# Input statistics at the head of the transposed-score loop, output additions behind the normalisation, transposes two banks later

**Profile.** One profiled execution on the slowest core, in us unless ns is written; L12 is line 12 of the kernel. 1 busy time (PEld: TensorE's weight loads), 2 busy tenths in 40 slices (PEclk: granted clock), 3 DMA queues, 4 the chain that ended last, 5 costly groups with the idle time before them and its releaser, 6 DMA issues. The chain is left out here.

```text
span 1796.8 us, 58969 instructions
## 1 busy us (share of the span) xinstructions
PE 1668.0 (93%) x22405; PEld 1226.1 (68%) x22405; DVE 1345.0 (75%) x2969; ACT 1170.1 (65%) x2209; POOL 923.0 (51%) x828
## 2 busy tenths in 40 slices
PE   1689999999999999999999999999999999999985
PEld 1457677777777767777777776777777777677664
DVE  3767888777788877788877778887777888777652
ACT  0457766667776666676666677666667766666743
POOL 5335555455555545555544555554555555455333
PEclk9789999999999999999999999999999999999988
DMA  2332223443223333322334332233433223432220
GB/s 64 95 97 67 77 77 107 107 108 85 76 81 85 108 107 97 89 78 75 96 108 108 96 81 78 79 101 107 108 85 81 80 80 108 107 106 75 58 65 24
DMA packets 265072, 157.70 MB, mean 88 GB/s; under 512 B 16034, under 2 KB 264611, under 8 KB 264868
## 3 DMA queue, kind: packets, MB, share of 16 engines
q1 hardware_dynamic: 264868, 154.47, 31.9%
HBM read 35.40 MB, written 16.78 MB: 29 GB/s over the span
## 5 line engine op out<-in xcount | busy, mean ns | idle before, releaser
L577 ACT ACTIVATE prob<-bank_s 128x512 f32<-128x512 f32 x512 | 304.9, 595 | 124.1 <-PE bank_s L989 120.5
L410 POOL TENSOR_TENSOR parts<-rest,parts 128x512 bf16<-128x512 f32 x128 | 150.0, 1172 | 315.5 <-ACT parts L517 315.5
L989 PEld LDWEIGHTS bank_s<-q_st,k_st 99*128 99x128 bf16 (+1 forms) x4096 | 188.6, 100 | 80.4 <-issue 27.5
L989 PE MATMUL bank_s<-q_st,k_st 99*128 99x64 bf16 (+1 forms) x4096 | 207.4, 194 | 0.0
L983 PE MATMUL bank_s<-mask_b,ident_b 128*128 128x512 bf16 x512 | 199.6, 390 | 4.3 <-DMA q_st<-neg_p 4.3
L446 ACT ACTIVATE v_own<-bank_p 128x256 f32<-128x256 f32 x128 | 48.3, 377 | 222.2 <-PE bank_p L907 221.4
L400 POOL TENSOR_SCALAR x_in<-x_in,mv,rstd 128x256 f32<-128x256 f32 x128 | 189.9, 1491 | 5.8 <-POOL rstd L392 5.8
L457 ACT ACTIVATE sq<-qk 128x512 f32<-128x512 f32 x128 | 151.2, 1181 | 52.0 <-DVE qk L664 52.0
L685 DVE TENSOR_REDUCE smax<-bank_o 128x4 f32<-128x512 f32 x256 | 166.8, 683 | 4.4 <-PE bank_o L967 4.4
L685 DVE TENSOR_REDUCE smax<-bank_s 128x4 f32<-128x512 f32 x256 | 166.4, 680 | 4.6 <-PE bank_s L967 4.6
L355 POOL TENSOR_TENSOR gate<-gate,rest 128x512 f32<-128x512 f32 x64 | 80.0, 1269 | 149.4 <-ACT rest L484 149.4
(11 more groups left out here) (132 smaller groups left out, 4416.3 us busy)
## 6 DMA issues: line engine op xcount, KB each, us to landing
q_st<-parts SPq DMA_DIRECT2D x384, 128.0 KB, 2.5
k_st<-parts SPq DMA_DIRECT2D x384, 128.0 KB, 2.5
x_in<-x SPq DMA_DIRECT2D x32, 512.0 KB, 4.0
x<-x SPq DMA_DIRECT2D x32, 512.0 KB, 3.8
out<-x SPq DMA_DIRECT2D x32, 512.0 KB, 3.0
q_st<-neg_p SPq DMA_DIRECT2D x96, 16.0 KB, 2.1
xT<-wqkT SPq DMA_DIRECT2D x1, 512.0 KB
w_v<-wvT SPq DMA_DIRECT2D x1, 256.0 KB
```

The costliest lines, as they stand in the source:

```text
L410: nc.gpsimd.tensor_tensor(parts[:, 2, :, P * t:P * t + P], rest[t % 2][:, :, :], parts[:, 1, :, P * t:P * t + P], ALU.subtract)\
L577: nc.scalar.activation(prob[n % 3][:, :, :].rearrange("p h q -> p (h q)"), bank_s[n % 2][:, :], ACT.Exp).then_inc(prob_ready, 1)
L989: last = nc.tensor.matmul(dst[P - (hi - lo):P, WINDOW * j:WINDOW * j + WINDOW], k[0:ROWS, h, lo:hi], q[0:ROWS, h, WINDOW * i:hi], start=Fa ...
```

**Timings so far.**

- median of 3 runs: 1796.91 us
- profiled execution: 1798.65 us, span 1796.8 us, granted TensorE clock 0.982
- TensorE matmuls (PE) busy: 1668.0 us, 93%
- VectorE (DVE) busy: 1345.0 us, 75%
- ScalarE (ACT) busy: 1170.1 us, 65%
- GpSimd (POOL) busy: 923.0 us, 51%
- first transpose of `x_in` in two neighbouring bodies: 860.50 us and 913.28 us, 52.8 us apart

**Computes.**

```python
h = layernorm(x)                              # per token, over 256 channels
q, k = rmsnorm(h @ wq.T + bq) * qn, rmsnorm(h @ wk.T + bk) * kn   # per head of 16
v = h @ wv.T + bv
s = (q @ k.T) * 16 ** -0.5                    # per head; key <= query, less than 64 apart
x = x + softmax(s) @ v @ wo.T + bo
h = layernorm(x)
xr = mu_r * h + (1 - mu_r) * previous_token(h)
xk = mu_k * h + (1 - mu_k) * previous_token(h)
x = x + sigmoid(xr @ W_r.T) * (square(relu(xk @ W_k.T)) @ W_v.T)
```

**Patch.** The statistics of the input (`stats_1`, `aggregate`) leave the first loop of VectorE and stand before bank 0 of the second. Pool's normalisation of the input, which needs them, is woven in pairs between the four `part_2` steps. Pool's output additions wait until VectorE has written all of `xn2`. TensorE's transposes of `xn2` stand behind bank 3 of the first loop where they stood behind bank 1.

```diff
--- before.py
+++ after.py
@@ -360,6 +360,25 @@
                 nc.gpsimd.tensor_tensor(xk_lo[:, k, :], xk[:, k, :], xk_hi[:, k, :].bitcast(FP32),
                                         ALU.subtract).then_inc(xk_lo_ready, 1)
 
+            def normalise(e, t):
+
+                if t == 0:
+                    count = held(pool, e.after(1, 1))
+                    pool.wait_ge(dve_consts, 1)
+                    pool.wait_ge(ln1_rstd, count)
+                nc.gpsimd.tensor_scalar(x_in[:, t, :], x_in[:, t, :], mv1[:, t, 0:1], rstd1[:, t:t + 1],
+                                        ALU.subtract, ALU.mult).then_inc(xn1_ready, 1)
+
+            def part_2(s, f, t):
+
+                if t % 2 == 0:
+                    if past(count := s.after_half(STACK_LOADS, STACK_LOADS)):
+                        pool.wait_ge(stack_loaded[s.parity][t // 2], count)
+                pool.wait_ge(rest_ready, f.after(TILES, t + 1))
+                pool.wait_ge(part1_ready, f.after(TILES, t + 1))
+                nc.gpsimd.tensor_tensor(parts[:, 2, :, P * t:P * t + P], rest[t % 2][:, :, :],
+                                        parts[:, 1, :, P * t:P * t + P], ALU.subtract).then_inc(part2_ready, 1)
+
             def output(g, t):
 
                 pool.wait_ge(kvr_ready, g.after(TILES, t + 1))
@@ -390,27 +409,12 @@
                     nc.gpsimd.tensor_scalar(rstd1[:, :], mv1[:, :, 1], LN_EPS, None, ALU.add).then_inc(ln1_eps, 1)
                     pool.wait_ge(ln1_eps, e.after(1, 1))
                     nc.gpsimd.tensor_tensor(rstd1[:, :], rstd1[:, :], minus_half[:, :], ALU.pow).then_inc(ln1_rstd, 1)
-                if lead:
-
-                    for t in range(TILES):
-                        if t == 0:
-                            count = held(pool, e.after(1, 1))
-                            pool.wait_ge(dve_consts, 1)
-                            pool.wait_ge(ln1_rstd, count)
-                        nc.gpsimd.tensor_scalar(x_in[:, t, :], x_in[:, t, :], mv1[:, t, 0:1], rstd1[:, t:t + 1],
-                                                ALU.subtract, ALU.mult).then_inc(xn1_ready, 1)
-                if front:
-                    for t in range(TILES):
-
-                        if t % 2 == 0:
-                            if past(count := s.after_half(STACK_LOADS, STACK_LOADS)):
-                                pool.wait_ge(stack_loaded[s.parity][t // 2], count)
-                        pool.wait_ge(rest_ready, f.after(TILES, t + 1))
-                        pool.wait_ge(part1_ready, f.after(TILES, t + 1))
-                        nc.gpsimd.tensor_tensor(parts[:, 2, :, P * t:P * t + P], rest[t % 2][:, :, :],
-                                                parts[:, 1, :, P * t:P * t + P], ALU.subtract)\
-                            .then_inc(part2_ready, 1)
-
+                for t in range(TILES):
+                    if front:
+                        part_2(s, f, t)
+                    if lead and t % 2 == 0:
+                        normalise(e, t)
+                        normalise(e, t + 1)
                 if lead:
                     for k in range(KT):
 
@@ -426,6 +430,9 @@
                     pool.wait_ge(ln2_eps, s.after(1, 1))
                     nc.gpsimd.tensor_tensor(rstd2[:, :], rstd2[:, :], minus_half[:, :], ALU.pow).then_inc(ln2_rstd, 1)
                 if ffn:
+
+                    if attend:
+                        pool.wait_ge(xn2_ready, s.after(TILES, TILES))
                     for t in range(TILES):
                         output(g, t)
 
@@ -811,10 +818,6 @@
                     if front and n in QK_AT:
                         sum_squares(f, QK_AT.index(n))
                         clip(f, QK_AT.index(n) + 1)
-                    if lead and n in V_AT:
-                        stats_1(e, 2 * V_AT.index(n))
-                if lead:
-                    aggregate(st1, mv1, e, ln1_stats, ln1_mv)
                 if front:
                     sum_squares(f, TILES - 2)
                     clip(f, TILES - 1)
@@ -851,6 +854,10 @@
                 for n in range(BANKS):
 
                     t = n // 4
+                    if lead and n == 0:
+                        stats_1(e, 0)
+                        stats_1(e, 2)
+                        aggregate(st1, mv1, e, ln1_stats, ln1_mv)
                     if front and n in SPLIT_AT:
                         less_part_0(f, g, SPLIT_AT.index(n), ffn)
                     if attend and n % 4 == 3:
@@ -1061,7 +1068,7 @@
                         if n % (BANKS // 2) == 0:
                             pe.wait_ge(stack_loaded[s.parity][2 * n // BANKS], s.after_half(STACK_LOADS, STACK_LOADS))
                         scores_a(s, n)
-                    if ffn and n == 1:
+                    if ffn and n == 3:
                         pe.wait_ge(xn2_ready, g.after(TILES, TILES))
 
                         if front:
```

**Outcome.** Faster: a run takes 2.5% less time than it did.

The changed kernel takes 1751.76 us (median of 4 runs, 1750.15 to 1755.1) against 1796.72 us for the kernel before (now the median of 4 runs, 1796.06 to 1797.23): a ratio of 0.9751, 95% interval 0.9740 to 0.9763. That is 45 us less.

The account below looks back on a forecast made before the run. TensorE was taken to bound the body, with one recurring wait before the transposes of xn2. From 1797 us, 44 us won and 3 us charged gave 1756 us, range 1746 to 1780.

Parts of the forecast that it names:

- one wait per sequence: TensorE before the transposes of xn2, waiting for VectorE's normalisation: 44 us over 29 waits to win, about 1.5 us per sequence.
- Pool's output additions wait for VectorE's normalisation: In a steady body, normalisations fall from 3.01 us towards 1.38 us, bringing xn2 forward by 1.6 us, more than TensorE's 1.37 us idle.
- further cover: First loop: two more banks of scores ahead of TensorE's transposes of xn2 help hide the wait; no separate size given.
- VectorE's relief from the statistics: First loop: statistics leaving it relieve VectorE by about 1.5 us, so its maxima can follow TensorE's earlier start.
- The price that was charged: Second loop's head: two pairs of statistics, 1.48 us, before VectorE's first subtraction; charged 0.1 us per sequence, 3 us.
- it now gets there earlier: Second loop's head: VectorE should arrive earlier, since Pool's normalisation no longer runs beside its RMS steps; no size given.

**Why the prediction was right.**

**What bounds the body.** The prediction said that TensorE runs without gaps but for one wait per sequence, in front of the transposes of the second layer norm's output, and that taking this wait away would shorten the kernel by about 44 us. That is what happened: 1796.72 us became 1751.76 us, TensorE's waits for that normalisation fell from 49.2 to 5.0 us, and a steady body lost 1.46 us (52.67 to 51.21 us), all of it in the stretch that holds the wait. Because every later stretch was already as long as TensorE's own work, the earlier start was carried to the end of the body undiminished; in a steady body TensorE is now busy for all of its 51.21 us.

**What took the wait away.** The main cause of the gain is that Pool's output additions wait for VectorE's normalisation. Side by side, the four normalisations took 3.01 us; with the additions held back they take 1.38 us. With that wait as the only change the kernel took 1751.61 us, the whole gain, and with the whole change but for that wait it took 1780.61 us. Pool sits idle for 1.5 us for it, which costs nothing: behind the additions it still waits 1.65 us for ScalarE before its next work.

The Trainium skill, "SBUF — State Buffer", section "Who interferes with whom", says that VectorE and GpSimd share one pair of memory ports as an exclusive lock, that a `tensor_scalar` whose operands meet certain conditions can enter a mode that takes it, and that of the two the one which issues first keeps it for its whole instruction. Whether this normalisation ran in such a mode, no run here shows. The trace agrees as to who paid: Pool's additions started first (869.26 against 869.32) and took 2.92 us where they take 2.79 us alone, while the normalisation took 1.63 us longer. Whether it is a lock or a division of bandwidth, no run here tells apart.

**The two other parts.** The prediction counted the later place of the transposes as further cover, and VectorE's relief from the statistics as what lets its maxima follow the earlier start. Neither was needed. With the transposes two banks later as the only change the kernel took 1776.00 us, with 0.50 us of the wait left in a body; on top of the held-back additions the later place adds nothing (1751.61 us without it and without the statistics' move, 1751.76 us with both), because the normalised tile is then ready 0.06 us before TensorE comes for it at the old place, behind the second bank. With the statistics moved alone the kernel took 1797.51 us, ratio 1.0002.

**The price that was charged.** The prediction took 0.1 us per sequence, 3 us in all, for the statistics that now stand before VectorE's first subtraction in the second loop. This was the mis-sized term: the second loop is 25.98 us long before and after, so the statistics cost nothing there. The prediction counted 1.48 us of work and left out the aggregation behind the statistics (0.37 us); together they take 1.70 us, from 877.25 to 878.95 us. Against that stand 0.53 us for which VectorE had been idle at this place, and 0.78 us by which it now gets there earlier, as the prediction expected without giving a size: its scaling of q and k ends 8.20 us behind TensorE's first ffn_k matmul, where it was 8.98. So the subtraction starts 0.30 us later, and the half microsecond that its result used to lie ready before ScalarE took it swallows that (0.55 us before, 0.26 us now).

**The sum.** 1756 us were forecast, 41 us less; 1751.76 were measured, 45 us less. The prediction put the win at 44 us, which is all the waits but the longest, of 5.0 us. That this came out so close is in part luck: one more of the 29 waits it kept, of 4.0 us, lies in the tail of the program, and the waits of the bodies with a full pipeline add up to 40.1 us. Between TensorE's transposes of the input in the first and in the last of these bodies, 29 bodies on, the profiled executions differ by 42.2 us (1531.26 against 1489.05 us), of which the wait is 40.1.

The ends make up the rest of the 47.3 us between the two spans: 7.0 us less in the tail, 1.9 us more at the head. In the tail the two last waits for the normalisation stay but shrink, from 9.1 to 5.0 us together, and a stall without a releaser at the loop's exit is 0.3 us where it was 3.1. That stall comes and goes: it was 2.8 us with the held-back additions alone, in a kernel just as fast. Other terms of the tail go both ways: a wait for Pool grew from 9.5 to 12.0 us, and the same 1397 matmuls were busy 109.5 us where it was 112.5, at a granted clock of 0.92 where it was 0.89. At the head TensorE's wait for Pool's normalisation of the input, which now comes later, grew from 8.9 to 14.6 us, and other terms there took most of this back.

**What to carry to other kernels.**

When a wait of the bounding engine ends on an instruction that takes longer in the steady state than in the first body of the same program, look at what the neighbouring engine does in those microseconds: here 3.01 against 1.38 us betrayed Pool's additions, which had all the time in the world. Ordering the work that nobody waits for behind the work that somebody waits for costs one semaphore wait and gave all of the 45 us. Moving the consumer later treats the same wait from its other end: alone it gave 21 us, and once the wait is gone it is worth nothing, so count the two as alternatives and not as a sum. Taking work off the producer's engine behind the instruction that is waited for left the wait where it was (48.4 of 49.2 us) and gave nothing.

**What the runs showed of the hardware.**

VectorE's instructions do not all suffer alike beside Pool. In the kernel before, VectorE's RMS steps (the arithmetic of the rmsnorm of q and k) ran beside Pool's normalisation of the input; in the changed kernel they don't. The clip of the projected q and k out of a PSUM bank, the scaling of q and k, and two RMS steps, as groups over the whole span (busy us, mean ns of one | idle before), first before, then after:

```profile
L664 DVE TENSOR_SCALAR qk<-bank_p 128x512 f32<-128x512 f32 x128 | 87.7, 685 | 23.6 <-PE bank_p L923 16.1
...
L849 DVE TENSOR_TENSOR qk<-qk,rms_r 128x512 f32<-128x512 f32 x128 | 85.7, 731 | 1.1
...
L794 DVE SCALAR_TENSOR_TENSOR rms_r<-rms_w,rms_r 128x128 f32<-128x128 f32 x32 | 16.2, 508 | 1.1
L785 DVE SCALAR_TENSOR_TENSOR rms_r<-rms_w,rms_r 128x128 f32<-128x128 f32 x32 | 16.2, 508 | 1.1
```

```profile
L671 DVE TENSOR_SCALAR qk<-bank_p 128x512 f32<-128x512 f32 x128 | 87.9, 686 | 29.6 <-PE bank_p L930 24.1
...
L852 DVE TENSOR_TENSOR qk<-qk,rms_r 128x512 f32<-128x512 f32 x128 | 79.9, 686 | 1.2
...
L801 DVE SCALAR_TENSOR_TENSOR rms_r<-rms_w,rms_r 128x128 f32<-128x128 f32 x32 | 9.4, 292 | 1.1
L792 DVE SCALAR_TENSOR_TENSOR rms_r<-rms_w,rms_r 128x128 f32<-128x128 f32 x32 | 9.3, 292 | 1.1
```

The means over the span, 508 against 292 ns and 731 against 686 ns, take in bodies at the ends without Pool's work beside them; in the steady body that starts at 867.36 us the two RMS steps took 0.54 and 0.53 us. They touch other tiles than Pool does, so it is not a matter of the tile. Nor does the kind of instruction settle it: in the same body the step between them (L791, started at 893.89 us), a SCALAR_TENSOR_TENSOR of the same shape that also reads two tiles in SBUF, took 0.29 us while Pool was busy too. The two slow ones started 0.15 and 0.17 us behind the start of one of Pool's instructions (892.85 and 894.05 us); whether that decides it, no run shows.

The clip reads PSUM. One per body now runs partly beside Pool's additions and took 0.68 us there (852.55 us in the steady body), the mean before being 685 ns.

Pool was slowed too. Its four normalisations of the input took 6.04 us in a steady body beside those steps, with a median of 1231 ns and a longest of 2347 ns over the span; now a pair takes 2.45 us, and the longest is 1239 ns. The move of the statistics and the weaving, run alone, moved the kernel's time by nothing measurable (1797.51 us): time freed on engines that the bounding engine does not wait for stays there.
